# Another order of loads, transposes and projection units in the first phase of a transformer layer

## The diff under test

GpSimd issues the loads in another order: tiles 0 to 3, head 0's keys slice, tiles 4 and 5, values, tiles 6 to 8, head 1's keys slice, and so on. The four slices of the rotation's table wait for other loads: the first one for head 1's keys. The 24 units have another order, with head 0's first keys unit at the head, and the lists of TensorE, ScalarE and VectorE are written anew for it. Nothing is computed that was not computed before, and two filler matmuls more run.

```diff
@@ -102,10 +102,10 @@
 
 UNITS = []
 
-UNITS += [("V", 0, 0), ("K", 0, 0), ("V", 0, 1), ("K", 1, 0), ("V", 0, 2), ("Q", 0, 0)]
-UNITS += [("V", 0, 3), ("K", 0, 1), ("K", 1, 1), ("V", 0, 4), ("Q", 1, 1), ("Q", 0, 1)]
-UNITS += [("K", 1, 2), ("Q", 1, 2), ("V", 0, 5), ("Q", 0, 2), ("V", 0, 6), ("V", 0, 7)]
-UNITS += [("K", 0, 3), ("Q", 1, 3), ("Q", 1, 0), ("K", 0, 2), ("Q", 0, 3), ("K", 1, 3)]
+UNITS += [("K", 0, 0), ("V", 0, 0), ("V", 0, 2), ("V", 0, 1), ("K", 1, 0), ("K", 1, 1)]
+UNITS += [("K", 0, 1), ("V", 0, 3), ("Q", 0, 1), ("Q", 0, 0), ("V", 0, 4), ("Q", 1, 1)]
+UNITS += [("V", 0, 5), ("Q", 0, 2), ("Q", 1, 2), ("V", 0, 6), ("Q", 1, 0), ("K", 1, 2)]
+UNITS += [("V", 0, 7), ("Q", 1, 3), ("Q", 0, 3), ("K", 0, 3), ("K", 0, 2), ("K", 1, 3)]
 NSTART = len(UNITS)
 for g_ in range(1, NP):
     UNITS += [("V", g_, u) for u in range(8)]
@@ -407,32 +407,32 @@
                 transpose_tile(1)
                 keep_running(8)
                 transpose_tile(2)
-                keep_running(12)
+                keep_running(10)
+                transpose_tile(3)
+                keep_running(4)
                 units(0, 1)
-                transpose_tile(3)
-                units(1, 2)
                 transpose_tile(4)
-                units(2, 3)
                 transpose_tile(5)
-                units(3, 5)
+                units(1, 4)
                 transpose_tile(6)
                 transpose_tile(7)
-                units(5, 7)
+                units(4, 6)
                 transpose_tile(8)
-                units(7, 8)
+                units(6, 8)
                 transpose_tile(9)
-                units(8, 10)
+                units(8, 9)
                 transpose_tile(10)
+                units(9, 11)
                 transpose_tile(11)
-                units(10, 12)
+                units(11, 12)
                 transpose_tile(12)
-                units(12, 13)
+                units(12, 14)
                 transpose_tile(13)
-                units(13, 14)
+                units(14, 15)
                 transpose_tile(14)
-                units(14, 15)
+                units(15, 16)
                 transpose_tile(15)
-                units(15, NSTART)
+                units(16, NSTART)
                 e.wait_ge(dC2, 3 * 16)
                 scores(0)
                 scores(1)
@@ -600,59 +600,60 @@
                 rstd_of(3)
                 evac_first_half(2)
                 normalize(3)
-                evac_unit(0)
                 evac_first_half(3)
                 rstd_of(4)
                 normalize(4)
+                rstd_of(5)
+                evac_unit(0)
+                normalize(5)
+                evac_first_half(4)
+                evac_first_half(5)
                 evac_unit(1)
-                evac_first_half(4)
-                rstd_of(5)
-                normalize(5)
+                rstd_of(6)
+                normalize(6)
                 evac_unit(2)
-                rstd_of(6)
-                evac_first_half(5)
-                normalize(6)
-                evac_unit(3)
                 rstd_of(7)
                 normalize(7)
                 evac_first_half(6)
-                evac_unit(4)
+                evac_unit(3)
                 evac_first_half(7)
                 rstd_of(8)
                 normalize(8)
+                evac_unit(4)
                 evac_unit(5)
+                evac_first_half(8)
                 rstd_of(9)
                 normalize(9)
-                evac_first_half(8)
                 evac_unit(6)
-                evac_unit(7)
-                evac_first_half(9)
                 rstd_of(10)
                 normalize(10)
+                evac_first_half(9)
+                evac_unit(7)
                 evac_unit(8)
+                evac_first_half(10)
                 rstd_of(11)
                 normalize(11)
                 evac_unit(9)
-                evac_first_half(10)
-                evac_first_half(11)
                 rstd_of(12)
                 normalize(12)
+                evac_first_half(11)
                 evac_unit(10)
+                evac_unit(11)
+                evac_first_half(12)
                 rstd_of(13)
                 normalize(13)
-                evac_first_half(12)
-                evac_unit(11)
+                evac_unit(12)
                 rstd_of(14)
                 normalize(14)
                 evac_first_half(13)
-                evac_unit(12)
+                evac_unit(13)
                 rstd_of(15)
                 normalize(15)
                 evac_first_half(14)
-                evac_unit(13)
                 evac_unit(14)
+                evac_unit(15)
                 evac_first_half(15)
-                for u in range(15, NSTART):
+                for u in range(16, NSTART):
                     evac_unit(u)
                 exps(0)
                 exps(1)
@@ -846,36 +847,37 @@
                 evac_second_half(3)
                 stats(5)
                 evac_second_half(4)
+                evac_second_half(5)
                 stats(6)
-                rotate(1)
-                evac_second_half(5)
                 stats(7)
-                rotate(3)
+                stats(8)
                 evac_second_half(6)
-                stats(8)
                 evac_second_half(7)
+                rotate(0)
                 stats(9)
-                rotate(5)
+                rotate(4)
                 evac_second_half(8)
                 stats(10)
+                rotate(5)
                 evac_second_half(9)
+                rotate(6)
                 stats(11)
-                rotate(7)
+                evac_second_half(10)
                 stats(12)
-                evac_second_half(10)
+                rotate(8)
+                rotate(9)
                 evac_second_half(11)
                 stats(13)
+                evac_second_half(12)
                 stats(14)
                 stats(15)
-                evac_second_half(12)
-                rotate(8)
                 evac_second_half(13)
-                rotate(10)
                 rotate(11)
+                rotate(13)
                 evac_second_half(14)
-                rotate(12)
+                rotate(14)
                 evac_second_half(15)
-                for u in (13, 15, 18, 19, 20, 21, 22, 23):
+                for u in (16, 17, 19, 20, 21, 22, 23):
                     rotate(u)
                 e.wait_ge(dC2, 3 * 16)
                 after_exp(0)
@@ -922,21 +924,33 @@
                     e.wait_ge(dXa[a % 4], 16 * (a // 4 + 1))
                     e.tensor_tensor(out=XA[a % 4][:, :], in0=XA[a % 4][:, :], in1=BS[cb % 2][:, :], op=ALU.add).then_inc(gB, 1)
 
-
-                for t in range(NT):
+                def load_x(t):
                     if t >= 4:
                         e.wait_ge(aN, t - 3)
                     e.dma_start(out=XS[t % 4][:, :], in_=bass.AP(x_d.tensor, t * 128 * E, [[E, 128], [1, E]])).then_inc(dX[t % 4], 16)
-                    if t == 3:
-                        load_wv(0)
-                    if t == 4:
-                        load_head(wk, wk_d, 0, dWk)
-                    if t == 6:
-                        load_head(wk, wk_d, 1, dWk)
-                    if t == 8:
-                        load_head(wq, wq_d, 0, dWq)
-                    if t == 9:
-                        load_head(wq, wq_d, 1, dWq)
+
+
+                load_x(0)
+                load_x(1)
+                load_x(2)
+                load_x(3)
+                load_head(wk, wk_d, 0, dWk)
+                load_x(4)
+                load_x(5)
+                load_wv(0)
+                load_x(6)
+                load_x(7)
+                load_x(8)
+                load_head(wk, wk_d, 1, dWk)
+                load_x(9)
+                load_x(10)
+                load_head(wq, wq_d, 0, dWq)
+                load_x(11)
+                load_x(12)
+                load_head(wq, wq_d, 1, dWq)
+                load_x(13)
+                load_x(14)
+                load_x(15)
                 for g in range(1, NP):
 
                     e.wait_ge(pU, last_unit_of_pair("V", g - 1) + 1)
@@ -1019,12 +1033,13 @@
                                 in_=bass.AP(tab_d.tensor, c * 1024, [[2 * S, 128], [1, 1024]])).then_inc(dTab[c], 16)
 
                 e.dma_start(out=idn[:, :], in_=idn_d).then_inc(dC, 16)
-                e.wait_ge(dX[3], 16)
+                e.wait_ge(dWk[1], 16)
                 load_tab(0)
-                e.wait_ge(dX[3], 32)
+                e.wait_ge(dX[2], 48)
                 load_tab(1)
-                e.wait_ge(dX[2], 48)
+                e.wait_ge(dWq[1], 16)
                 load_tab(2)
+                e.wait_ge(dX[3], 64)
                 load_tab(3)
                 for cst, cst_d in ((tri, tri_d), (one, one_d), (onf, onf_d)):
                     e.dma_start(out=cst[:, :], in_=cst_d).then_inc(dC2, 16)
```

## What the kernel has to compute

```python
xn = layernorm(x)                            # x: (8, 2048, 2048) f32
q, k, v = xn @ wq, xn @ wk, xn @ wv          # 16 heads of 128
q, k = apply_rope(q), apply_rope(k)
scores = einsum('bqhd,bkhd->bhqk', q, k) / sqrt(128)   # + causal mask
out = einsum('bhqk,bkhd->bqhd', softmax(scores), v).reshape(B, S, E) @ wo
w_t = clip(round(weight / (mean(abs(weight)) + 1e-10)), -1, 1)
x = x + out + (xn @ (w_t * scale).T + bias)
```

## The kernel as it stood

| | us |
|---|---|
| time, median of 3 runs | 1415.42 (1415.18 to 1415.61) |
| the profiled execution | 1415.13 |
| its span, slowest core | 1413.6 |
| TensorE busy | 1393.2 (99%) |
| VectorE busy | 786.7 (56%) |
| ScalarE busy | 715.8 (51%) |

### Its profile

How to read it: one execution, slowest core, us unless ns; L and a number is a source line. 1 busy time by engine, 2 the same in 40 slices (tenths; PEclk the granted TensorE clock), 3 DMA queues, 4 the chain that set the end, 5 groups by cost and what they waited for, 6 DMA issues and landing times.

```text
span 1413.6 us, 24345 instructions; the slowest of 8 cores (1409.4 to 1413.6 us)
## 1 busy us (share of the span) xinstructions
PE 1393.2 (99%) x7814; PEld 748.5 (53%) x7814; DVE 786.7 (56%) x1301; ACT 715.8 (51%) x1011; POOL 117.5 (8%) x133
## 2 busy tenths in 40 slices
PE   6999999999999999999999999999999999999999
PEld 3665744754664564474475466444444444444444
DVE  4795477568579859868976975775501001001111
ACT  4773699789767758757767766774300000000000
POOL 1100000000000000000000000000012111121232
PEclk9999999999999999999999999999999999999999
DMA  9945254454234434424425220049373643545354
GB/s 230 286 146 90 70 140 105 106 134 105 61 97 91 113 81 94 94 77 105 113 69 120 75 46 16 16 151 244 91 245 105 134 127 90 118 117 113 92 150 133
DMA packets 56056, 162.16 MB, mean 115 GB/s; under 512 B 6144, under 2 KB 14464, under 8 KB 51840
## 3 DMA queue, kind: packets, MB, share of 16 engines
q1 hardware_dynamic: 35776, 83.80, 21.1%
q0 software_dynamic: 9360, 54.53, 19.5%
q10 hardware_dynamic: 10800, 22.29, 4.2%
HBM read 157.45 MB, written 36.70 MB: 137 GB/s over the span
## 4 chain that ended last, share of the span: by engine, by line
PE 94%; DMA 3%; DVE 1%; ACT 1%; issue 1%; DVEq 0%; SPq 0%; ACTq 0%; POOLq 0%
PE pj L339 31%; PE pj L329 15%; PE sc L495 7%; PE sc L464 6%; PE pv L495 4%; PE pj L495 4%; PE pj L464 3%; PE pv L464 3%; PE pv L387 3%; PE sc L363 3%; PE sc L364 3%; PE pv L388 3%; PE pj L319 2%; DMA xst<-x 2%; DMA xa<-x 2%; PE sc L356 1%
## 5 line engine op out<-in xcount | busy, mean ns | idle before, releaser
L578 ACT ACTIVATE et<-sc,bias 128x1024 bf16<-128x1024 f32 x320 | 314.2, 985 | 150.2 <-PE sc L364 92.0
L339 PE MATMUL pj<-xnT,wk_s 128*128 128x512 bf16 x1024 | 245.9, 382 | 4.7 <-DVE xnT L707 4.7
L329 PE MATMUL pj<-wv_s,xnT 128*128 128x256 bf16 x2048 | 244.3, 273 | 0.4 <-issue 0.4
L339 PE MATMUL pj<-xnT,wq_s 128*128 128x512 bf16 x1024 | 242.5, 379 | 0.0
L329 PEld LDWEIGHTS pj<-wv_s,xnT 128*128 128x128 bf16 x2048 | 199.4, 98 | 44.0 <-issue 1.1
L724 DVE TENSOR_TENSOR tt<-rr,tab_s 128x1024 bf16<-128x1024 bf16 x128 | 156.4, 1222 | 38.7 <-ACT rr L553 36.9
L339 PEld LDWEIGHTS pj<-xnT,wk_s 128*128 128x128 bf16 x1024 | 99.6, 98 | 118.7 <-issue 8.1
L339 PEld LDWEIGHTS pj<-xnT,wq_s 128*128 128x128 bf16 x1024 | 99.3, 98 | 114.0
L744 DVE TENSOR_TENSOR acc<-acc,et 128x1024 f32<-128x1024 f32 x96 | 117.4, 1223 | 52.3 <-ACT et L578 50.4
L833 DVE TENSOR_TENSOR ob<-sc,xa 128x512 f32<-128x512 f32 x32 | 21.9, 691 | 185.8 <-PE sc L495 137.4
L923 POOL TENSOR_TENSOR xa<-xa,bs 128x512 f32<-128x512 f32 x64 | 80.7, 1263 | 354.8 <-DMA xa<-x 243.5
(11 more groups left out here) (105 smaller groups left out, 1572.2 us busy)
## 6 DMA issues: line engine op xcount, KB each, us to landing
wst<-wf SPq DMA_DIRECT2D x64, 512.0 KB, 5.0
xst<-x POOLq DMA_DIRECT2D x16, 1024.0 KB, 11.5
xa<-x SPq DMA_DIRECT2D x64, 256.0 KB, 5.0
y<-ob ACTq DMA_DIRECT2D x64, 256.0 KB, 4.9
wv_s<-wv POOLq DMA_DIRECT2D x8, 1024.0 KB, 11.4
wk_s<-wk POOLq DMA_DIRECT2D x16, 512.0 KB, 7.7
wq_s<-wq POOLq DMA_DIRECT2D x16, 512.0 KB, 7.4
wtT_scr<-qt SPq DMA_DIRECT2D x32, 256.0 KB, 2.8
```

The costliest lines, as they stand in the source:

```text
L329: mm = e.matmul(bank[:, (k // 16) * 256:(k // 16 + 1) * 256], cols(xnT, eb * S + tile * 128, 128, NT * S), cols(wv, eb * 256, 256, NT * 25 ...
L339: mm = e.matmul(bank[:, :], cols(w, (a % 2) * NT * 128 + s * 128, 128, NT * 256), cols(xnT, s * S + c * 512, 512, NT * S), start=(s == 0), ...
L578: e.activation(out=ET[x % NET][:, 0:n], in_=sc[:, 0:n], func=AF.Exp, scale=INV_SQRT_D, bias=bias3[:, :]).then_inc(aE, 1)
```

## Measured

About level: a run takes 0.38% more time than it did.

The changed kernel takes 1421.53 us (median of its runs) against 1415.42 us before: the ratio is 1.0038, 95% interval 1.0027 to 1.0049. It is slower by 0.38%, some 5.4 us. In some executions the cores of a die run at a lower clock: the medians are over all executions, the ratios leave those out, and without them the two medians are 1420.41 and 1415.30 us.

The account below looks back on a forecast made before the run. TensorE was taken as packed behind the first phase, so only that phase's end counted: tile 9's statistics at 61.2 plus 71.7 us make 132.9, 2.5 us later than before, giving 1417.9 us, range 1412.3 to 1421.6.

Parts of the forecast that it names:

- the case that was held likeliest: Whole kernel: time within 0.2% of before, chance 0.42, against 0.20 for faster and 0.38 for slower.
- The loads come forward: First phase's loads: at 3.45 us per MB, keys land at 23, tile 4 at 26, head 1's keys at 50.5.
- The lead: TensorE, first phase: at 57.4 us six units and eight transposes done where before five units, about 4 us ahead.
- The table's landing: First table slice: asked for at 50.5, lands 7.9 to 12.5 us later, say 59.5; the first rotation waits on VectorE.
- The waits of TensorE behind it: TensorE, first phase: 2.3 us given back at tile 9's transpose, then 1.9, 1.0 and 1.0 at tiles 10, 11, 12.
- The sum: First phase's end: tile 9's statistics at 61.2 plus 71.7 us make 132.9, 2.5 us later than before.
- the strongest way to clearly slower: Table lands 12.5 us after its issue, everything behind it slips 3.5 us more, kernel takes 1421.4 us.
- That part of the forecast: VectorE: six rotations instead of four ahead of tile 12's copy; tiles 10, 11, 12 cost TensorE 1.9, 1.0, 1.0 us.

## Looking back

### Why the prediction was right, and which of its terms were off

The change made the kernel slower by 0.38% (1.0027 to 1.0049), some 5.4 us. 2.5 us were forecast, with a range of up to 6 us: the mechanism and the direction were right and the size was too small. The range held with nothing to spare (1421.53 us against an upper end of 1421.6), and the case that was held likeliest, within 0.2%, was not the one that came. The main cause is the one that was forecast: the first slice of the rotation's table was asked for only when head 1's keys had landed, at 48.6 us, and landed at 61.0. VectorE works through its list in order, had come to the first rotation at 53.4, and stood still for 7.7 us. Everything behind it in the list, tile 9's statistics first, came late. With that one wait put back behind tile 3 and all else changed, the kernel took 1415.74 us, the time of before (ratio 1.000), and the first phase ended at 128.7 us in the mean of the cores instead of 132.4. The same wait put into the kernel before, alone, made it slower by 0.56%.

Point by point, on the slowest core:

- **The loads come forward nearly as computed.** A rate of 3.45 us for 1 MB of source gave tile 4 at 26 (measured: it was there when VectorE came to its statistics at 25.4) and head 1's keys at 50.5 (measured 48.6). The landings of tiles 2 and 4 before, 15.8 us apart with 4.5 MB between them, make 3.5 us; after the change the 10 MB from tile 2 to head 1's keys took some 3.25 us each.
- **The lead was mis-sized by the clock.** Six units and eight transposes were to be done at 57.4 and were at 58.7. Counted with the same six units, the lead on this core was 1.9 us, where the forecast's 57.4 makes it 3.2; it was 1.4 us in the mean of the eight. TensorE's clock alone cost 1.65 us: after an idle stretch of 2.1 us in front of tile 5's transpose the granted clock fell to 0.50 (1.2 GHz) from 38 to about 41.5 us, and three values units took 12.15 us instead of 10.5. The row of that stretch in the changed kernel (busy us of PE, PEld, DVE, ACT, POOL, then the granted clock, the DMA share, GB/s):

```profile
38.00:40.00 2.00, 2.00 (x11) 1.41 (x10) 1.47 (x3) 0.66 (x1) 0.00 (x0) 0.50 1.00 377
```

  The forecast had no term for the clock. The kernel before paid such a stretch too, on its first keys unit (6.0 us instead of 3.6, after 4.7 us idle). The Trainium skill, "TensorE: Matmul & The Clock Gate", section "What's actually happening", says that the activity monitor runs freely and does not start anew with the kernel, so the moment of a change varies. The trace agrees: on two of the eight cores the clock did not fall, after 2.1 and 2.2 us idle, and the units took 10.6 us; on the six others it fell after 2.1 to 2.6 us. Those two cores had the forecast's lead: they stood at tile 8's transpose at 55.7 and 56.1 us, 3.4 and 3.0 ahead of the mean before on the same count, the six others at 57.8 to 58.7. It bought them nothing, as their rotations waited longest for the table, 8.6 and 8.4 us, and their phases ended at 132.8 and 133.0.
- **The table's landing was mis-sized, and this is the term that counts.** 9 us from issue to landing were put in, without a reason, though the slices before had a median of 10.8; 12.4 came. With the issue 1.9 us earlier than forecast, the slice landed at 61.0 instead of 59.5. The range of the trace before (7.9 to 12.5 us) held it. With 10.8 in place of 9 the same sum would have given 1419.7 us. Tile 9's statistics were to start at 61.2 and started at 62.8.
- **The waits of TensorE behind it were right.** 2.3, 1.9, 1.0 and 1.0 us were forecast at tiles 9, 10, 11 and 12; measured were 2.7 at tile 9, 1.7 and 0.6 at tile 10 and behind it, 0.1 at tile 11 and 1.0 behind tile 12's transpose, where a values unit waited for the copy of tile 11 that stands behind six rotations. They add up to 6.2 forecast and 6.0 measured. From tile 9's statistics to the end of the phase it took 72.1 us, against 71.7 forecast.
- **The sum.** The phase was to end at 132.9 and ended at 134.9. Of the 2.0 us that are missing, 1.6 were there when tile 9's statistics started, from the table's landing. The case that was named as the strongest way to clearly slower, a landing 12.5 us after the issue and 1421.4 us, is close to what came, in part by luck: 12.4 us came, but from an earlier issue, so that the landing was 1.5 us later than in the sum and not 3.5.
- **What the forecast left out is the spread over the cores.** The metric is the slowest of eight. From the issue of the slice to the start of the multiplication that waited for it went 11.6 to 12.7 us on six cores and 6.5 and 7.7 us on two; these two ended the phase at 129.7 and 128.1 us, within 1 us of the mean before, the six at 132.8 and later. So 9 us were too few even for a middling core, and for the slowest one the long end of the range was the figure to use.

Two other explanations fell. That VectorE's new list, with six rotations ahead of tile 12's copy instead of four, costs the time whenever the table comes: with the early slice and this very list, TensorE had no wait at tiles 9 to 12 on seven of the eight cores, and one of 0.8 us on the eighth. That part of the forecast is a consequence of the late start, not a cause of its own. And that the transfer's lateness costs by itself: with the slice as late as in the changed kernel but tile 9's statistics put ahead of the first rotation, the kernel took 1416.89 us (ratio 1.0007, 0.9997 to 1.0016), so reordering two entries in a list gave back most of it (2.8 of the 3.7 us by which the phase had ended later).

Why the new order brings nothing even without the late slice: the phase's loads fill the DMA engines (a busy share of 0.94 to 1.10, as the profile counts it, in every stretch of 5 us from 20 to 65 us), so whatever is moved forward pushes something else back. The slice at its early place put tile 6's statistics from 38.5 to 40.6 us and the lead at tile 8 from 1.4 us to 0.0, both in the mean of the cores. At a place behind tile 5 the next slice was late and a later rotation waited 1.0 to 3.8 us; the time was 1417.0 us, the same as before the change (ratio 0.9999). Filler that kept the clock up on all cores, added to that, changed nothing at the phase's end (mean 130.0 us with and without it): only three cores had still been slowed, and a transpose behind the values units waited for its tile, 2.5 us on one of the cores.

The Trainium skill, "DMA: Bandwidth & Descriptors", section "Issuing engines are not separate DMA queues", says that transfers of different issuing engines run on the same 16 DMA engines and interleave. The trace agrees: the slice was alone in its own queue and yet took 12.4 us beside the loads of the other queue, where the quickest of the four slices, asked for at 89.8 us when the DMA engines were busy for 0.6 of the time, took 4.1 us.

What stays open: with all four slices at their old places and the rest changed, the kernel took 1419.76 us (1419.08 over the executions compared, ratio 1.0015, 1.0004 to 1.0025), clearly more than before, though no rotation waited for the table. Its first phase ended 1.1 us later than before the change in the one execution profiled; the slowest core lost 4.1 us on a wait for a load some 850 us later. That wait differs between the kernels (at most 1.5 us before, 0.2 after the change), and the reason was not found. With only the first slice early the ratio was 1.000. Whether the new order by itself costs nothing or about 1 us is therefore not settled.

### What to carry to other kernels

When an instruction in an in-order list is made to depend on a later transfer, price not the transfer but all that stands behind the instruction, and look for work of the same engine that can go ahead of it. While the loads are the bottleneck, moving one forward is paid for by another, so list each load with its landing and its first consumer before and after the change. A trigger like "when the other load has landed" adds the full latency of a crowded queue, and with several cores the slowest one counts, so take the long end of the latencies that the trace shows, and never less than their median without a reason.

### What the runs showed of the hardware that was not expected

One table slice of 512 KB took between 4.1 and 12.4 us from issue to landing within one execution on one core: 12.4 us when it was asked for at 48.6 us, among the other loads, 5.8 at 71.2 and 4.1 at 89.8. The first rotation's wait for the same slice ran from 0.3 to 8.6 us over the eight cores, though the slice was asked for within 46.7 to 48.6 us on all of them.

A stretch of 2.1 to 2.6 us in which TensorE was idle was followed by half the clock for up to some 3.5 us on six cores and by none of it on two, whose stretches were 2.1 and 2.2 us; nine filler matmuls in that stretch kept the full clock on all eight, where five had it in the same kernel without them.
